# Adapter rows loaded straight from the pools, the first batch's slices inside the second fold, and six more accumulations on GpSimd

## The diff under test

The eight copies of picked adapter rows from one DRAM tensor to another are gone; the pools are laid out by adapter, the four indices are read into registers early, and `load_stack` reads the pools with them, after the raw load of step 8. The LoRA products stand one fold step later. All eight slices of batch 0 stand inside the second fold, with their gates, products and high and low parts; two of the four bias spreads stand in it and two in the first batch. GpSimd accumulates six bias terms of the second layer too (`POOL_ACC`), into tiles of its own instead of `path_t`, and adds the identity to the path tiles after its terms 9 and 13. The stage products move to banks 4 to 7, the turns to banks 0 and 1. The four amp gates of batch 0 share one tile. The first batch is written out ahead of the loop, and the sync engine's batches are all written out.

```diff
-PATH_LOAD = ((1, 2, 3, 4), (11, 12, 13, 14))
+PATH_LOAD = ((3, 4, 5, 6), (10, 11, 12, 13))
...
-        LORA_STEP = {5: 1, 6: 2, 7: 3, 8: 4, 9: 5, 10: 6, 11: 7, 12: 8}
-        SLICE_STEP = {1: 0, 4: 1, 7: 2, 10: 3}
-        PATH_STEP = {3: 0, 4: 1, 5: 2, 6: 3, 12: 4, 13: 5, 14: 6, 15: 7}
+        LORA_STEP = {6: 1, 7: 2, 8: 3, 9: 4, 10: 5, 11: 6, 12: 7, 13: 8}
+        LORA_LAG = 3
+        SLICE_STEP = {1: 0, 2: 1, 3: 2, 5: 3, 6: 4, 8: 5, 9: 6, 10: 7}
+        PATH_STEP = {4: 0, 5: 1, 6: 2, 7: 3, 11: 4, 12: 5, 13: 6, 14: 7}
+        PRODUCT_STEP = {7: 0, 9: 1, 10: 2, 11: 3}
+        SPREAD_STEP = {11: 0, 12: 1}
+        H_STEP = {12: (0, 1), 13: (2, 3)}
...
+        Y_BANK, TURN_BANK, LORA_BANK, SQUARE_BANK = KT, 0, 2, 3
+        SPREAD_AT = {3: 2, 4: 3}
...
             def load_stack(bb):
 
-                q_rows = q_pick[bass.ds(bb, 1)].rearrange("o h r c -> (o h r) c")
-                a_rows = a_pick[bass.ds(bb, 1)].rearrange("o h r c -> (o h r) c")
+                q_rows, a_rows = [rows[bass.ds(adapter[bb], 1)].rearrange("o h r c -> (o h r) c")
+                                  for rows in (q_pool, a_pool)]
...
-                    if was == "E" and wl == 0 and wk in POOL_ACC:
-                        sp.wait_ge(lo_done, LO_FOLD + wk + 1)
-                        sp.wait_ge(pool_acc, POOL_ACC.index(wk) + 1)
+                    if was == "E" and wk in POOL_ACC:
+                        sp.wait_ge(lo_done, LO_FOLD + wl * FT + wk + 1)
+                        sp.wait_ge(pool_acc, wl * len(POOL_ACC) + POOL_ACC.index(wk) + 1)
...
+                if g == RING - 1:
                     sp.wait_ge(small_in, 32)
+                    for bb in range(B):
+                        adapter.append(sp.value_load(idx_i[0:1, bb:bb + 1], min_val=0, max_val=NADAPT - 1))
+                if g == 2 * RING:
+                    sp.wait_ge(const_done, 5)
                     sp.wait_ge(pooled, 64)
-                    for bb in range(B):
-                        v = sp.value_load(idx_i[0:1, bb:bb + 1], min_val=0, max_val=NADAPT - 1)
-                        for pool_rows, pick in ((q_pool, q_pick), (a_pool, a_pick)):
-                            sp.dma_start(pick[bb], pool_rows.rearrange("h (a r) c -> a h r c", a=NADAPT)[
-                                bass.ds(v, 1)].rearrange("o h r c -> (o h) r c")).then_inc(picked, 16)
-                    sp.wait_ge(const_done, 5)
-                    sp.wait_ge(picked, 2 * B * 16)
                     load_stack(0)
...
-            with sp.Fori(0, B - 1) as b:
-                batch(b, True)
-            batch(B - 1, False)
+            for b in range(B):
+                batch(b, b < B - 1)
...
+            def accumulate(l):
+
+                own.inc(nc.gpsimd.memset(total, 0.0), pool)
+                for n, k in enumerate(POOL_ACC):
+                    g, e = at["E", l, k], l * FT + k
+                    pool.wait_ge(raw_in[g % RING], raw_value(g))
+                    own.inc(nc.gpsimd.tensor_scalar(part[:, :], raw_slot[g % RING][:, D:2 * D],
+                                                    col[:, ENT_B + e:ENT_B + e + 1], None, ALU.mult), pool)
+                    nc.gpsimd.tensor_tensor(total, total, part[:, :], ALU.add).then_inc(pool_acc, 1)
+                    pool.wait_ge(pool_acc, l * len(POOL_ACC) + n + 1)
+                    if l == 1 and k in (9, 13):
+                        path_identity((9, 13).index(k))
+                pool.wait_ge(acc_done, acc_value((l + 1) * FT))
+                nc.gpsimd.tensor_tensor(bias[:, 2 * l, :], bias[:, 2 * l, :], total, ALU.add).then_inc(pool_joined, 1)
...
+            for k in range(FT + RING):
+                j = k - RING
...
+                if k == 2:
+                    stage_sum(0, 0)
+                    stage_sum(0, 1)
+                    stage_high(0, 0)
+                    stage_high(0, 1)
...
+                if j in SLICE_STEP:
+                    s = SLICE_STEP[j]
+                    if s < KT:
+                        first_gate(s, gates)
+                    else:
+                        if s > KT:
+                            act.wait_ge(h_done, s - KT)
+                        first_gate(s, turn_first)
+                    if 0 < s < KT:
+                        turn_abs(0, s - 1, gates)
+                    if s == KT - 1:
+                        turn_abs(0, KT - 1, gates)
+                        for m in range(KT):
+                            turn_sin(0, m, gates)
+                if j in H_STEP:
+                    for m in H_STEP[j]:
+                        first_high(m)
...
-            def batch(b, with_next):
+            def batch(b, with_next, first=False):
+                if first:
+                    act.wait_ge(stage_done, STAGES * KT)
...
-                if l == 0 and k in POOL_ACC:
+                if k in POOL_ACC:
                     return
...
             for k in range(FT):
+                if k == 0:
+                    pe.wait_ge(lsum_done, ITEMS)
                 ent_step(1, k)
                 if k in SLICE_STEP:
                     first_slice(SLICE_STEP[k])
                 if k in PATH_STEP:
                     path_turn(PATH_STEP[k])
-            first_slice(4)
-            spread_bias(0)
-            spread_bias(1)
-            first_slice(5)
-            first_slice(6)
-            spread_bias(2)
-            first_slice(7)
-            spread_bias(3)
-            pe.wait_ge(bias_sum, STAGES - 1)
+                if k in SPREAD_STEP:
+                    spread_bias(SPREAD_STEP[k])
+            pe.wait_ge(bias_sum, 2)
```

More of the change, by code:

```diff
@@ L117, in build @@
         raw = sb("raw", [P, 3, 2 * D])
+        part = sb("part", [P, D])
         idx_i = sb("idx_i", [P, B], I32)
@@ L150, in build @@
         turn = [mod[:, 0, :], mod[:, 1, :], lsum[0], lsum[1]]
+        turn_first = [mod[:, 0, :]] * KT
+        total = mod[:, 1, :]
         gates = [amp[:, m, :] for m in range(KT)]
@@ L159, in build @@
         am_h, am_l = late_l[:, 0, :], late_l[:, 1, :]
[L162 to L165, removed]
+        a_pool = nc.dram_tensor("a_pool", (NADAPT, 2, RANK, D), F32, kind="Internal").ap()
+        q_pool = nc.dram_tensor("q_pool", (NADAPT, 2, RANK, 2 * D), F32, kind="Internal").ap()
         w_in = [sem(f"w_in{k}") for k in range(KT)]
@@ L189, in build @@
         pooled = sem("pooled")
-        picked = sem("picked")
         stack_in = sem("stack_in")
@@ L258, in acc_value @@
         def acc_value(e):
-            return e - sum(k < e for k in POOL_ACC)
+            return e - sum(l * FT + k < e for l in range(L) for k in POOL_ACC)
         def raw_value(g):
@@ L312, in stage_bank, with spread_bank @@
             return bank[ENT_BANK[st // 2] + k][:, :]
+        def spread_bank(n):
+            return bank[KT + n] if n < 2 else bank[LORA_BANK]
         def order(with_next):
@@ L338, in _ @@
             sp.dma_start(a_raw, aa).then_inc(a_in, 16)
+            adapter = []
             def load_stack(bb):
-                q_rows = q_pick[bass.ds(bb, 1)].rearrange("o h r c -> (o h r) c")
-                a_rows = a_pick[bass.ds(bb, 1)].rearrange("o h r c -> (o h r) c")
+                q_rows, a_rows = [rows[bass.ds(adapter[bb], 1)].rearrange("o h r c -> (o h r) c")
+                                  for rows in (q_pool, a_pool)]
                 sp.dma_start(q_stack[0:2 * RANK, :].bitcast(F32), q_rows).then_inc(stack_in, 16)
@@ L394, in batch @@
                     sp.wait_ge(out_done, b * NT + i + 1 + NT)
-                    sp.dma_start(out[bass.ds(b, 1)].rearrange("a p t d -> (a p) t d")[:, i, :],
-                                 res[:, i, :]).then_inc(stored[i], 16)
+                    sp.dma_start(out[b, :, i, :], res[:, i, :]).then_inc(stored[i], 16)
                 if with_next:
@@ L400, in batch @@
                         sp.wait_ge(stored[i], b * 16 + 16)
-                    sp.dma_start(res, xr[bass.ds(b + 1, 1)].rearrange(
-                        "a p t d -> (a p) t d")).then_inc(res_in, 16)
+                    sp.dma_start(res, xr[b + 1]).then_inc(res_in, 16)
             sp.dma_start(gb[:, :, :], gb_rows.partition_broadcast(P)).then_inc(gb_in, 16)
             sp.wait_ge(acc_done, acc_value(L * FT))
+            sp.wait_ge(pool_acc, L * len(POOL_ACC))
             sp.dma_start(res, xr[0]).then_inc(res_in, 16)
-            with sp.Fori(0, B - 1) as b:
-                batch(b, True)
-            batch(B - 1, False)
+            for b in range(B):
+                batch(b, b < B - 1)
             for i in range(NT):
@@ L444, in _, with path_identity @@
                                             None, ALU.mult).then_inc(path_b_set, 1)
[L446 to L457, removed]
+            def accumulate(l):
[11 more added lines that the diff above has]
+                nc.gpsimd.tensor_tensor(bias[:, 2 * l, :], bias[:, 2 * l, :], total, ALU.add).then_inc(pool_joined, 1)
+                pool.wait_ge(pool_joined, l + 1)
+            def path_identity(l):
```

(165 more changed lines are left out.)

18 lines of the change are left out of this document (7 added, 11 removed).

## The computation

```python
# x: (4, 512, 512); one adapter index per batch, rank 16; all float32
c = x @ W.T + ((x @ A[idx].T) @ Bm[idx].T) * scalings[idx]
amp, ph = sigmoid(c @ amp_w + amp_b), tanh(c @ ph_w + ph_b) * pi
h = (cos(ph) + sin(ph)) * amp
for l in range(2):
    ent = (h @ ent_w[l] + ent_b[l]) @ ent_pw[l] + ent_pb[l]      # 512 -> 2048 -> 512, linear
    h = layer_norm(h + ent) * ln3_g[l] + ln3_b[l]
    interf = sum over p of (h @ path_w[l, p] + path_b[l, p]) * (cos(phase[l, p]) + sin(phase[l, p]))
    h = layer_norm(h + interf) * ln4_g[l] + ln4_b[l]
return x + h
```

## The kernel as it stood

| quantity | value |
| --- | --- |
| median of 3 runs | 472.66 us (471.32 to 473.12) |
| profiled execution: its own time, its span | 470.94 us, 469.1 us |
| TensorE busy | 430.3 us, 92% of the span |
| VectorE / ScalarE / GpSimd busy | 273.2 / 240.6 / 143.5 us |
| TensorE busy from 220 to 470 us | 238.07 of 250 us |
| first product of the first batch's stages starts at | 185.55 us |

### One profiled run, no edit

How to read it: one execution, slowest core, us unless ns; L and a number is a source line. 1 busy time by engine, 2 the same in 40 slices (tenths; PEclk the granted TensorE clock), 3 DMA queues, 4 the chain that set the end, 5 groups by cost and what they waited for, 6 DMA issues and landing times.

```text
span 469.1 us, 6205 instructions
## 1 busy us (share of the span) xinstructions
PE 430.3 (92%) x1958; PEld 349.2 (74%) x1958; DVE 273.2 (58%) x376; ACT 240.6 (51%) x451; POOL 143.5 (31%) x308
## 2 busy tenths in 40 slices
PE   8999269885999996999999999999999999999992
PEld 7888157664888864888888778888877888878881
DVE  5857027979686457377605666725376751464454
ACT  6635024349775786355574164567245558324331
POOL 3490034311011000172100666300377310176425
PEclk9999769997999999999999999999999999999998
DMA  8753163366446300100000340000151000013002
GB/s 272 277 217 151 50 248 133 118 223 246 164 150 224 116 1 13 78 0 1 1 1 0 135 159 0 0 0 0 49 189 56 0 0 0 0 69 112 1 0 89
DMA packets 12935, 41.59 MB, mean 89 GB/s; under 512 B 1890, under 2 KB 1890, under 8 KB 11876
## 3 DMA queue, kind: packets, MB, share of 16 engines
q1 hardware_dynamic: 12484, 38.21, 22.6%
q10 hardware_dynamic: 432, 3.15, 1.8%
HBM read 35.58 MB, written 6.55 MB: 90 GB/s over the span
## 4 chain that ended last, share of the span: by engine, by line
issue 45%; PE 21%; POOL 15%; DMA 6%; DVE 6%; SPq 3%; ACT 3%; POOLq 1%; DVEq 0%; ACTq 0%
PE bank L1023 10%; PE bank L1036 9%; POOL root L470 4%; POOL raw L491 3%; DMA a_pick<-a_pool 2%; DMA raw<-in_ent 2%; DVE bias L808 1%; POOL var L473 1%; POOL raw L497 1%; POOL var L468 1%; DMA gb<-in_gb_rows 1%; POOL corr L469 1%; PE bank L1169 1%; DVE h_l L800 1%; ACT h_h L534 1%
## 5 line engine op out<-in xcount | busy, mean ns | idle before, releaser
L1023 PE MATMUL bank<-stage_h,z_h 128*128 128x512 f32 x192 | 77.0, 401 | 0.4 <-DVE z_l L954 0.4
L1023 PE MATMUL bank<-stage_h,z_l 128*128 128x512 f32 x192 | 75.5, 393 | 0.0
L1023 PE MATMUL bank<-stage_l,z_h 128*128 128x512 f32 x192 | 75.1, 391 | 0.0
L712 ACT ACTIVATE bank<-work 128x512 f32<-128x512 f32 x64 | 38.3, 599 | 60.1 <-DVE work L944 31.6
L468 POOL TENSOR_TENSOR var<-sumsq,eps_sum 128x2 f32<-128x2 f32 (+1 forms) x33 | 7.9, 239 | 195.7 <-ACT bank L712 195.7
L948 DVE SCALAR_TENSOR_TENSOR work<-bank,rstd,bias 128x512 f32<-128x512 f32 x48 | 36.0, 750 | 47.2 <-PE bank L1023 47.2
L1023 PE MATMUL bank<-x_h,mb_h 128*128 128x512 f32 x128 | 52.1, 407 | 6.5 <-DVE stage_l L838 5.4
L703 ACT ACTIVATE z_h<-bank 128x512 fp32r<-128x512 f32 x48 | 28.7, 597 | 51.4 <-PE bank L1169 51.4
L1023 PE MATMUL bank<-x_l,mb_h 128*128 128x512 f32 x128 | 50.6, 395 | 0.0
L1023 PE MATMUL bank<-x_h,mb_l 128*128 128x512 f32 x128 | 50.6, 395 | 0.0
L954 DVE TENSOR_TENSOR z_l<-bank,z_h 128x512 fp32r<-128x512 f32 x48 | 33.1, 689 | 18.7 <-ACT z_h L703 18.6
(11 more groups left out here) (160 smaller groups left out, 955.2 us busy)
## 6 DMA issues: line engine op xcount, KB each, us to landing
raw<-in_ent SPq DMA_DIRECT2D x26, 512.0 KB, 3.4
raw<-in_xr SPq DMA_DIRECT2D x4, 1024.0 KB, 5.3
out<-raw SPq DMA_DIRECT2D x16, 256.0 KB, 2.5
work<-in_ent SPq DMA_DIRECT2D x6, 512.0 KB, 4.5
amp<-in_xt ACTq DMA_DIRECT2D x3, 1024.0 KB, 4.9
fold<-in_ap SPq DMA_DIRECT2D x8, 256.0 KB, 5.7
raw<-in_path SPq DMA_DIRECT2D x4, 512.0 KB, 4.0
work<-in_path SPq DMA_DIRECT2D x4, 512.0 KB, 3.3
```

What stands on the lines that cost most here:

```text
L712: nc.scalar.activation(bank[7][:, :], work[:, i, :], ACT.Square, accum_out=sumsq[:, n:n + 1]).then_inc(sq_done, 1)
L1023: last = nc.tensor.matmul(dst, a, b, start=n == 0, stop=n == len(passes) - 1)
```

## Expected

TensorE sets the end, so what counts is how early the stages start. Gains of 13 + 7 + 6 less 5 us returned make 21 us: 472.7 - 21 = 451.7 us; predicted 451.5 us, range 443 to 461.

## On the chip

Run time went down by 2.9%.

| | before | after |
| --- | --- | --- |
| median | 471.99 us (4 runs, 471.21 to 473.12) | 458.14 us (4 runs, 458.0 to 458.32) |
| span of the profiled execution | 469.1 us | 456.2 us |
| first product of batch 0's stages | 185.55 us | 166.26 us |
| first product of batch 1's stages | 260.42 us | 247.00 us |
| first product of batch 3's stages | 410.63 us | 397.67 us |

The ratio is 0.9705, with a 95% interval of 0.968 to 0.9729: 13.9 us faster. The kernel before was timed again beside each of the two sets of experiments, at 473.47 and 472.92 us, so a difference of 1 to 2 us between kernels of different sets is not clear of that. The time lies inside the predicted range and 6.6 us above the point.

A forecast was written before the change was run, and what follows sets the result against it.

The forecast's parts named there:

- first term: Before the first LoRA product: without the eight copies the stacks land by about 45 us and the LoRA block slides forward 13 us.
- the wait for the first stage tile with its slow clock: TensorE's 5.4 us wait for the first `stage_l` tile: 5 us gained, plus about 2 us of slow clock behind it.
- the tail of the second fold: End of the second fold: the 3.8 us wait for `h_l` and about 2 us of gaps and slow clock go, 6 us.
- what returns: About 5 us given back, through GpSimd's late path identities and ScalarE's late load of the next x.
- the first path turn: Second fold: GpSimd adds path identities only after its term 9, which may hold this turn by 2 us.
- x in batch 0: ScalarE loads the next x after all stage tiles, then waits ahead of its first turned tile: about 3 us of TensorE.
- The strongest case against: GpSimd's slow accumulations make the second fold wait every other step, eating the whole gain: 476 us; chance of slower 0.02.
- the second term: Wait for the first `stage_l` tile: stage tiles come two iterations earlier, VectorE loses accumulations; 5 us plus about 2 us slow clock.
- the fold's two terms: The first `stage_l` tile's wait with slow clock, 7 us, and the end of the second fold, 6 us.

## Looking back

### Why the prediction was right, and what it mis-sized

**The main cause.** The adapter rows reach TensorE earlier. With the direct stack loads alone, put into the kernel before, the time fell from about 473 to 459.3 us; the whole change gives 458.1 us. The first LoRA product moved from 62.2 to 52.7 us in both. The wait of 12.1 us ahead of it shrank to 2.2 us with the loads alone, and is gone where the product also stands one fold step later. This was the prediction's first term, 13 us, and it held: the start of batch 0 moves by 12 us with the loads alone, the time by 14 us.

One step inside that term did not hold. The prediction had the stacks land at about 45 us; they landed at 52.6 us, since the last write of the pools, in their new layout, landed at 48.5 us and not at 40.4 us. The first product stood late enough in TensorE's list that this cost it 0.5 us at most. But the sync engine issues its next raw loads only then: with the old layout put back alone, the writes landed by 40.8 us and batch 0 started 3.2 us earlier, though the stack loads of batches 1 and 2 then came later and the kernel took 463.5 us.

**The slices inside the second fold do what was expected, and pay it back.** The change moves all eight slices of batch 0 into the second fold. The prediction gave 7 us for the wait for the first stage tile with its slow clock, and 6 us for the tail of the second fold. TensorE's waits of 5.4 and 3.8 us are indeed gone from the profile. But against the direct loads alone batch 0 starts only 7.3 us earlier (166.3 against 173.6 us), not 13 us, and the next batch starts only 1.5 us earlier (247.0 against 248.5 us).

**The step that failed is the size of what returns.** It is a term that was mis-sized, not a wait that was overlooked. The prediction subtracted 5 us: 2 us for the first path turn and 3 us for x in batch 0. The runs showed 12 us.

- The path turn. The identities came only after GpSimd's accumulation of term 9, the third of its six in the second layer. That was seen and put at 2 us. GpSimd's terms take 3.3 us and more each, and term 9 needs a raw tile that is loaded only once the last path tile is mixed: landed at 108.9 us, added by 112.3 us, identities done by 114.4 us. TensorE stood for 5.7 us and then took 2.1 us longer for its next work at the slow clock (transposes 1.12 against 0.44 us, fold step 4.13 against 2.75 us). With the identities after term 5 the kernel took 450.8 us, 7.4 us less.
- x in batch 0. ScalarE's wait of 2.97 us for x and TensorE's wait of 3.4 us are close to the 3 us that was predicted, but the slow clock behind it was not counted (nine products, 0.43 us apart instead of 0.23 us). With x loaded ahead of the last stage tiles batch 0 got 4.3 us shorter and the kernel took 454.6 us, 3.5 us less; the missing 0.8 us is a start of the batch that came 1.1 us later for reasons ahead of the edit.
- Two of the four bias spreads (0.85 us each) now stand inside batch 0. That moves time from ahead of the batch into it and explains part of the 5.9 us by which batch 0 got longer (80.7 against 74.9 us); it is no loss over the whole.

With both waits taken away the kernel took 446.2 us, 12.0 us less than after the change and 26.8 us less than the kernel before, timed beside it. The prediction's gains were 13 + 7 + 6 = 26 us. So the gains were sized well as a sum, and what came back was 12 us and not 5 us: 26 - 12 = 14 us, and 13.9 us were measured.

**The strongest case against did not come.** It had GpSimd's accumulations hold the second fold at every other step. TensorE waited for GpSimd once. And what moving them earns is nothing: with the second layer's accumulations back on VectorE, and the identities added as each tile is mixed, the kernel took 450.5 us, the same as with the accumulations on GpSimd and the identities early. The prediction had counted VectorE's relief as part of the second term, and there was none: over the whole kernel VectorE was busy for 272.6 us with the six accumulations on GpSimd and for 271.4 us with them back. In the kernel after an accumulation of VectorE took 0.75 us with GpSimd idle and 1.18 to 1.80 us beside GpSimd's work.

**Not settled.** The 7 and 6 us of the fold's two terms were not measured one by one; only their sum, with both new waits removed, is: 446.2 against 459.3 us with the loads alone, 13.1 us.

### What to carry to other kernels

Before pricing a move, follow each list that it puts ahead of something else to the one item that TensorE needs: a job on an idle engine looks free until a needed result is queued behind it, and the item in front may itself wait for a load that starts late. Then look whether the engine that was to be relieved is less busy at all; here it was not. Compare the starts of the batches, and not just the end: 19.3 us gained before the stages and 6 us lost in batch 0 look like one small gain in the total. When a long stall is priced, add the slow clock behind it, here 2.1 us behind a wait of 5.7 us.

### What the runs showed of the hardware

**The layout of its destination set the rate of a write.** The writes of the pools took far longer to land once the pools were laid out by adapter. In the chain of waits of the kernel after:

```profile
39.12 9.37 DMA a_pool<-stage_l
```

This is the last of four writes, 256 KB from its issue to its landing, with the other three (1.25 MB) and a raw load in flight. In the kernel before it took 3.60 us, and with the old layout put back into the kernel after, with the raw load issued at 39.8 us, 3.6 to 3.8 us. The stretch from 36 to 42 us shows it as well, first in the kernel after and then with the old layout:

```profile
36.00:42.00 6.00, 6.00 (x28) 4.99 (x27) 4.23 (x5) 3.28 (x5) 0.00 (x0) 1.00 0.47 122
```

```profile
36.00:42.00 6.00, 6.00 (x28) 4.95 (x28) 3.92 (x5) 3.16 (x4) 0.00 (x0) 1.00 0.84 317
```

The last two columns are the mean busy share of the 16 DMA engines and GB/s: 0.47 and 122 against 0.84 and 317. The last part of the stretch holds the raw load too; from 36 to 39.5 us, before it was issued in either, they are 0.45 and 87 against 0.97 and 383. The destination is eight adapters of 16 rows in one, 128 rows in the other. The Trainium skill, "DMA: Bandwidth & Descriptors", section "Why a DMA increments its semaphore by 16 and not by 1", says that such a transfer is spread over the largest number of engines, up to 16, that divides the slowest dimension of both sides. By that rule the write runs on eight engines, and the trace agrees with a busy share of about half. The rate fell further, to less than a quarter (87 against 383 GB/s), and no run shows what slowed the rest. By the same rule the two stack loads that read both halves, from the old layout, where the slowest dimension is the two halves, would run on two; no run here shows the engines of these loads one by one, but TensorE waited 6.6 us instead of 2.2 us for the stacks in batches 1 and 2.

**VectorE beside GpSimd.** From 30 to 160 us of the kernel after, eleven of VectorE's bias accumulations (128x512, from SBUF tiles) found GpSimd idle for all or nearly all of their time and took 0.74 to 0.75 us each. The five that ran mostly beside GpSimd's instructions took 1.18 to 1.80 us. GpSimd's got longer too: its multiply of a 128x512 tile took 1.56 us at the shortest and 3.06 us at 106.5 us of the run with the early identities. One of the five in that run stayed at 0.75 us; which pairs of instructions disturb each other was not separated. Six accumulations moved away and the ones left behind grew, so VectorE's busy time did not fall.

**The clock behind a stall.** After the 5.7 us wait the products of 512 columns start 0.43 us apart for about 3 us, and 0.23 us apart before and after. The granted clock of the stretches below (the column before the last two) is between its two levels, 1.2 and 2.4 GHz, because the stretch holds both:

```profile
108.00:114.00 6.00, 0.76 (x4) 0.29 (x2) 2.90 (x2) 1.06 (x1) 5.61 (x7) 0.79 0.43 156
114.00:120.00 6.00, 5.56 (x19) 4.58 (x20) 1.50 (x2) 1.93 (x5) 0.38 (x1) 0.64 0.21 83
180.00:186.00 6.00, 3.29 (x9) 2.54 (x10) 3.78 (x6) 4.03 (x10) 0.30 (x2) 0.77 0.00 0
```

The last row is the start of batch 0's second stage, behind the 3.4 us wait. The waits of 1.4 us or less in the LoRA steps brought no such fall (the granted clock stays at 1.00 from 60 to 84 us), nor did the 2.2 us with the direct loads alone (1.00 from 48 to 60 us); the wait of 3.6 us with the old layout did. The Trainium skill, "TensorE: Matmul & The Clock Gate", gives 426.7 ns from start to start at 512 columns at the low level; the trace agrees with 0.43 us.
